# Cross-attention with a routed feed-forward layer on one core: who does the last sums and the places, and which attention steps are written out

### Which function is being tuned?

```python
x = x + xattn(layernorm(x), ctx, ctx, W_q, b_q, W_k, b_k, W_v, b_v, W_o, b_o, mask)
# feed-forward on xn = layernorm(x):
proj = einsum('bsd,ed->bse', xn, Wp)
gate_scores = einsum('bsd,ed->bse', l2norm(proj), l2norm(sim_matrix)) / temperature
top_v, top_i = top_k(gate_scores, 2)
gate_probs = softmax(top_v)
comb = sum(one_hot(top_i, 8) * gate_probs[..., None], axis=-2)
h = gelu(einsum('bsd,edf->ebsf', xn, W1) + b1)          # W1: 8 x 128 x 512
eo = einsum('ebsf,efd->ebsd', h, W2) + b2
x = x + einsum('ebsd,bse->bsd', eo, comb)
```

### What does the change do?

- The attention steps that were in loops are written out on TensorE, ScalarE, VectorE and GpSimd (the loop of the engine that issues the transfers stays).
- The places are computed on VectorE within its part of each tile; the numbers are kept in float32 until then, where they were int32.
- The scatters between the first tiles are three tiles apart (tiles 7 to 28), where they were two (7 to 21).
- All sums run on VectorE; ScalarE weights nothing and GpSimd sums nothing.
- The results of the two late chunks are loaded by halves: SP brings the first choice (k = 0) of both, ScalarE's queue the second. Chunks 0 and 1 are stored ahead of that, and the last chunk is stored in two halves from two queues.

```diff
-        def on_pool(b):
-            return b >= EARLY and b % 8 in POOL_OF_8
...
-        def store(eng, c):
-            eng.wait_ge(sum2, summed_before(CH * (c + 1), False))
-            eng.wait_ge(pool_sum2, summed_before(CH * (c + 1), True))
-            eng.dma_start(out[c * CH:(c + 1) * CH, :, :].rearrange("t p d -> p t d"), x2[:, c * CH:(c + 1) * CH, :]
-                          ).then_inc(stored, 16)
+        def late_results(eng, k):
+            all_returned(eng, N_TILES)
+            for c in range(PART // CH, NB // CH):
+                eng.dma_start(ys[:, c, k, :, :], res[c, k]).then_inc(y_loaded[c], 16)
+        def store(eng, a, n=CH):
+            eng.wait_ge(sum2, a + n)
+            eng.dma_start(out[a:a + n, :, :].rearrange("t p d -> p t d"), x2[:, a:a + n, :]).then_inc(stored, 16)
...
 # sync
-            all_returned(sp, N_TILES)
-            load_results(sp, PART // CH)
-            for c in range(LATER, NB // CH):
-                store(sp, c)
-            sp.wait_ge(stored, 16 * (NB // CH))
+            for c in range(EARLY // CH):
+                store(sp, c * CH)
+            late_results(sp, 0)
+            for c in range(EARLY // CH, NB // CH - 1, 2):
+                store(sp, c * CH)
+            store(sp, NB - CH, CH // 2)
+            sp.wait_ge(stored, 16 * (NB // CH + 1))
...
 # gpsimd (tensor, scalar and vector in the same way)
-            steps(pool, step, 0, 15, 5, 13)
+            for J in range(0, 16):
+                step(J, J)
...
             def give_back(j, m):
                 r = m % FRING
-                if has(j, 1, N_TILES):
-                    places(j + 1, m + 1)
...
-                elif j in (7, 9, 11, 13):
-                    k = (7, 9, 11, 13).index(j)
+                elif j in (7, 10, 13, 16):
+                    k = (j - 7) // 3
...
-                elif j in (15, 17, 19, 21):
-                    k = j // 2 - 7
+                elif j in (19, 22, 25, 28):
+                    k = (j - 19) // 3
...
-            for c in range(NB // CH):
-                mine = [b for b in range(c * CH, (c + 1) * CH) if on_pool(b)]
-                pool.wait_ge(weighted, TOPK * summed_before(CH * (c + 1), True))
-                for b in mine:
-                    nc.gpsimd.tensor_tensor(x2[:, b, :], ys[:, c, 0, b % CH, :], x2[:, b, :], ALU.add).then_inc(pool_sum1, 1)
...
 # scalar
-            act.wait_ge(p_step, 3)
-            for c in range(PART // CH):
-                weigh(c)
-            all_returned(act, N_TILES)
-            for c in range(PART // CH + 1, NB // CH):
-                load_results(act, c)
-            for c in range(LATER):
-                store(act, c)
-            act.wait_ge(p_step, 6)
-            for c in range(PART // CH, NB // CH):
-                weigh(c)
+            late_results(act, 1)
+            for c in range(EARLY // CH + 1, NB // CH - 1, 2):
+                store(act, c * CH)
+            store(act, NB - CH // 2, CH // 2)
...
 # vector
+            def places(j, m):
+                r = m % FRING
+                after_dma(dve, returned, j - FRING, r)
+                nc.vector.tensor_tensor(didx[:, r:r + 1], xt[:, r, D:D + 1], skip[:, j:j + 1] if known(j) else
+                                        skip[:, bass.ds(j, 1)], ALU.add).then_inc(FE["didx_ready"], 1)
...
                     nc.vector.tensor_copy(xtT[:, r, :], turned_rows(j + 3, r)).then_inc(FE["xtT_ready"], 1)
+                if has(j, 0, N_TILES):
+                    places(j, m)
...
-                mine = [b for b in range(c * CH, (c + 1) * CH) if b >= EARLY and not on_pool(b)]
+                mine = range(max(EARLY, c * CH), (c + 1) * CH)
```

More of the change, by code:

```diff
@@ L65, in xattn_moe_kernel @@
     EARLY = 11
-    LATER = 3
-    POOL_OF_8 = (2, 5, 7)
     assert NB % 4 == 0 and PART % 4 == 0 and max(PART_TILES) + AHEAD <= PTT
@@ L94, in xattn_moe_kernel @@
         iota_p = sb("iota_p", [P, 1])
-        dests = sb("dests", [P, NB, TOPK], i32)
+        dests = sb("dests", [P, NB, TOPK])
         fill = sb("fill", [P, ROW])
@@ L192, in xattn_moe_kernel @@
         again = sb("again", [P, P])
-        skip = sb("skip", [P, TT], i32)
+        skip = sb("skip", [P, TT])
         didx = sb("didx", [P, FRING], i32)
@@ L213, in xattn_moe_kernel @@
         pace = sb("pace", [P, 6, 416])
-        def on_pool(b):
-            return b >= EARLY and b % 8 in POOL_OF_8
-        def summed_before(b, pool):
-            return sum(on_pool(n) == pool for n in range(b))
         ps_s = est.enter_context(nc.psum_tensor("ps_s", [P, 4, 512], f32))
@@ L261, in xattn_moe_kernel @@
         y_loaded = [sem(f"y_loaded{c}") for c in range(NB // CH)]
-        sum1, sum2, weighted, pool_sum1, pool_sum2, stored = (
-            sem(n) for n in ("sum1", "sum2", "weighted", "pool_sum1", "pool_sum2", "stored"))
+        sum1, sum2, stored = (sem(n) for n in ("sum1", "sum2", "stored"))
         def after_y(eng, c):
@@ L446, in _ @@
                            allow_small_or_imprecise_dtypes=True).then_inc(consts, 1)
-            nc.gpsimd.iota(dests[:, :, :], [[P, NB], [NTOK, TOPK]], base=0, channel_multiplier=1).then_inc(consts, 1)
-            nc.gpsimd.iota(fill[:, D:D + 1].bitcast(i32), [[1, 1]], base=SKIP, channel_multiplier=0).then_inc(filled, 1)
+            nc.gpsimd.iota(dests[:, :, :], [[P, NB], [NTOK, TOPK]], base=0, channel_multiplier=1,
+                           allow_small_or_imprecise_dtypes=True).then_inc(consts, 1)
+            nc.gpsimd.memset(fill[:, D:D + 1], float(SKIP)).then_inc(filled, 1)
             pool.wait_ge(consts, N_CONSTS)
@@ L463, in destinations @@
                 settled(pool)
-                nc.gpsimd.tensor_copy(rows[:, r, :, :, D:D + 1].rearrange("p s k o -> p (s k o)").bitcast(i32), pair(dests, J)
+                nc.gpsimd.tensor_copy(rows[:, r, :, :, D:D + 1].rearrange("p s k o -> p (s k o)"), pair(dests, J)
                                       ).then_inc(E["dest_ready"], 1)
@@ L604, in between @@
                     destinations(NP - 1, NP - 1)
-                elif j in (15, 17, 19, 21):
-                    k = j // 2 - 7
+                elif j in (19, 22, 25, 28):
+                    k = (j - 19) // 3
                     scatter(NP - 1, NP - 1, k // TOPK, k % TOPK)
                     spread(9 + k)
[L609 to L614, removed]
-            for c in range(NB // CH):
-                mine = [b for b in range(c * CH, (c + 1) * CH) if on_pool(b)]
-                pool.wait_ge(weighted, TOPK * summed_before(CH * (c + 1), True))
-                for b in mine:
-                    nc.gpsimd.tensor_tensor(x2[:, b, :], ys[:, c, 0, b % CH, :], x2[:, b, :], ALU.add).then_inc(pool_sum1, 1)
-                for b in mine:
-                    pool.wait_ge(pool_sum1, summed_before(b + 1, True))
-                    nc.gpsimd.tensor_tensor(x2[:, b, :], ys[:, c, 1, b % CH, :], x2[:, b, :], ALU.add).then_inc(pool_sum2, 1)
+            steps(pool, give_back, 0, N_TILES - 1, LOOPED + 9, N_TILES - 2, FRING, between)
         @block.tensor
@@ L969, in _ @@
             pe.wait_ge(wpt_copied, 2)
-            steps(pe, step, 1, 15, 5, 14)
+            for J in range(1, 16):
+                step(J, J)
             after(pe, E["k_ready"], 16)
@@ L1270, in _ @@
             act.wait_ge(zeroed, 1)
-            steps(act, step, 1, 15, 5, 14)
+            for J in range(1, 16):
+                step(J, J)
             values_out(15, 15)
@@ L1637, in second_sum @@
             def second_sum(b):
-                dve.wait_ge(sum1, summed_before(b + 1, False))
+                dve.wait_ge(sum1, b + 1)
                 nc.vector.scalar_tensor_tensor(x2[:, b, :], ys[:, b // CH, 1, b % CH, :], p2[:, b:b + 1], x2[:, b, :],
@@ L1845, in _ @@
             dve.wait_ge(zeroed, N_ZEROS)
-            steps(dve, step, 0, 15, 6, 13)
+            for J in range(0, 16):
+                step(J, J)
             chosen_sums(12, 12)
@@ L1874, in _ @@
             dve.wait_ge(tab_ready, 3)
+            dve.wait_ge(skip_ready, 1)
             dve.wait_ge(wpt_copied, 2)
@@ L1890, in between @@
                     dve.wait_ge(tab_ready, 5)
+                    dve.wait_ge(skip_ready, 2)
             steps(dve, tile, 1, N_TILES, LOOPED, N_TILES - EARLY - 1, FRING, between)
```

### What did one profiled run look like?

One profiled execution on the slowest core, in us unless ns is written; L12 is line 12 of the kernel. 1 busy time (PEld: TensorE's weight loads), 2 busy tenths in 40 slices (PEclk: granted clock), 3 DMA queues, 4 the chain that ended last, 5 costly groups with the idle time before them and its releaser, 6 DMA issues.

```text
span 376.0 us, 14240 instructions
## 1 busy us (share of the span) xinstructions
PE 342.3 (91%) x3584; PEld 288.8 (77%) x3585; DVE 306.0 (81%) x972; ACT 290.3 (77%) x847; POOL 271.9 (72%) x506
## 2 busy tenths in 40 slices
PE   7899999999999999999998899999999999999900
PEld 3467777777777777777776699999889999999900
DVE  6778999999999999999999787786556666668884
ACT  4899999999999999999987857665556666666621
POOL 7532487777777877777755468899888878687773
PEclk9999999999999999999999999999999999999965
DMA  3122123321331211120000212222232222249247
GB/s 93 45 82 80 32 72 102 102 64 61 103 97 63 59 44 44 52 72 22 22 25 30 68 45 74 67 68 72 74 86 80 76 71 70 70 133 285 62 117 218
DMA packets 42567, 29.16 MB, mean 78 GB/s; under 512 B 5443, under 2 KB 39311, under 8 KB 42528
## 3 DMA queue, kind: packets, MB, share of 16 engines
q1 hardware_dynamic: 34992, 18.60, 18.3%
q0 software_dynamic: 4320, 8.53, 6.8%
q10 hardware_dynamic: 3216, 1.57, 1.5%
HBM read 17.53 MB, written 11.62 MB: 78 GB/s over the span
## 4 chain that ended last, share of the span: by engine, by line
PE 54%; DVE 22%; issue 10%; POOL 4%; ACT 3%; DMA 3%; DVEq 2%; POOLq 0%; SPq 0%; ACTq 0%
PE ps_s L774 14%; PE ps_s L785 14%; PE ps_t L665 6%; PE ps_o L676 5%; PE ps_s L649 4%; DVE sums L1373 4%; DVE mx L1356 3%; PE ps_s L639 3%; DVE rows L1441 2%; PE ps_t L767 2%; PE ps_x L696 2%; DVE pr L1366 2%; DMA ys<-results 1%; DVE x L1395 1%; DVE st L1405 1%
## 5 line engine op out<-in xcount | busy, mean ns | idle before, releaser
L590 POOL DMA_INDIRECT results<-eo,didx x71 | 70.7, 996 | 19.8 <-issue 13.2
L457 POOL DMA_INDIRECT lists<-rows,slots x64 | 66.7, 1042 | 17.8 <-issue 16.4
L785 PE MATMUL ps_s<-w2s,hT 128*128 x568 | 75.8, 277 | 0.1
L774 PE MATMUL ps_s<-xtT,w1c 128*128 128x128 f32 x568 | 75.5, 276 | 0.0
L1091 ACT ACTIVATE pT<-ps_t 77x512 f32<-77x512 f32 x128 | 73.8, 594 | 0.9 <-PE ps_t L665 0.9
L665 PE MATMUL ps_t<-identf,pr 128*77 128x128 f32 x512 | 72.7, 275 | 0.4 <-ACT pT L1091 0.3
L785 PEld LDWEIGHTS ps_s<-w2s,hT 128*128 128x128 f32 x568 | 69.1, 192 | 0.8 <-issue 0.4
L1189 ACT ACTIVATE w1c<-w1s 128x512 f32 x71 | 44.7, 630 | 31.9 <-PE ps_s L774 29.4
L774 PEld LDWEIGHTS ps_s<-xtT,w1c 128*128 128x128 f32 x568 | 69.0, 192 | 0.1
L1725 DVE TENSOR_TENSOR h<-ps_s,b1T 128x512 f32<-128x512 f32 x71 | 49.1, 691 | 19.4 <-PE ps_s L774 18.7
L665 PEld LDWEIGHTS ps_t<-identf,pr 128*77 128x77 f32 x512 | 58.6, 147 | 6.8 <-issue 4.6
(11 more groups left out here) (220 smaller groups left out, 621.3 us busy)
## 6 DMA issues: line engine op xcount, KB each, us to landing
xt<-lists SPq DMA_DIRECT2D x71, 66.0 KB, 1.9
ys<-results SPq DMA_DIRECT2D x14, 256.0 KB, 4.0
xin<-in_x_dram SPq DMA_DIRECT2D x16, 128.0 KB
w1s<-in_L_ffn_W_dram SPq DMA_DIRECT2D x8, 256.0 KB
w2s<-in_L_ffn_W_dram SPq DMA_DIRECT2D x8, 256.0 KB
out_dram<-x SPq DMA_DIRECT2D x5, 256.0 KB, 6.0
cin<-in_ctx_dram SPq DMA_DIRECT2D x16, 77.0 KB
results<-eo,didx POOLq DMA_INDIRECT x71, 2.4
```

The costliest lines, as they stand in the source:

```text
L457: nc.gpsimd.indirect_dma_start(lists, bass.IndirectOffsetOnAxis(ap=slots[:, r, s * TOPK + k:s * TOPK + k + 1], axis=0), rows[:, r, s, k, : ...
L590: nc.gpsimd.indirect_dma_start(results, bass.IndirectOffsetOnAxis(ap=didx[:, r:r + 1], axis=0), eo[:, r, :], None, bounds_check=TOPK * NTO ...
L774: last = nc.tensor.matmul(ps_s[:, r, c * P:(c + 1) * P], w1c[:, r, c * P:(c + 1) * P], xtT[:, r, :], start=True, stop=True)
L785: last = nc.tensor.matmul(ps_s[:, 2 + r, 0:D], hT[:, r, c * P:(c + 1) * P], w2s[:, bass.ds(e + c * D, D)], start=(c == 0), stop=(c == FC - 1))
```

### What were the times without the change?

| | |
|---|---|
| median of 3 runs | 378.99 us (378.09 to 379.06) |
| the profiled execution | 377.77 us, its span 376.0 us |
| busy share of the span | PE 91%, DVE 81%, ACT 77%, POOL 72% |
| granted TensorE clock, mean | 0.978 |
| chain that ended last | PE 54%, DVE 22%, issue 10%, POOL 4%, ACT 3%, DMA 3% |

### What did the forecast say?

It took TensorE to bound the tile stage, VectorE and ScalarE together attention, and a chain the tail. Its terms, -0.9 + 0.4 - 0.8 - 0.8 - 1.2 = -3.3 us, gave 375.7 us, range 372.6 to 378.6.

### Did it help?

Run time went down by 2.4%.

The changed kernel takes 369.59 us (median of 4 runs, 369.09 to 369.69) against 378.90 us before: a ratio of 0.9756, 95% interval 0.9739 to 0.9773, or 9.3 us less. The profiled execution takes 369.09 us, its span is 367.3 us against 376.0.

What follows compares the result with a forecast made beforehand.

Steps and rivals of the forecast that it cites:

- bound by TensorE: Tile stage: TensorE was said to set its time, with gaps in VectorE there.
- The 0.4 us for VectorE: Tile stage, last eleven tiles: VectorE, nearly full, takes over the places; 0.4 us added.
- where 0.8 us was expected: Tile stage: GpSimd computes no place ahead of each scatter, so the last scatter starts about 0.8 us sooner.
- 0.8 us was expected up to the last sum: Tail: sixteen late sums cost 4.9 us against 3.5, but half run within a former 5.05 us wait; 0.8 us sooner.
- Another 1.2 us: Tail: two chunks stored early and a halved last store take 1.2 us off 5.7 us behind the last sum.
- 0.9 us forecast: Attention: writing out the loops gives back about 0.1 us for each of eight to ten pairs, 0.9 us in all.
- The strongest way to the other side: Thirteen earlier batches delay late sums, halves land no sooner, places delay tile-stage bias sums: together 380.5 us; slower had chance 0.11.

### Why was the prediction wrong about the size?

The change gave 9.3 us where 3.3 were forecast. The span of the profiled execution became 8.7 us shorter, and the two traces split it so: 1.7 us until the first tile, 3.1 in the 70 tiles, 3.9 in the tail.

**Tile stage: the main miss.** The prediction said that TensorE bounds this stage, that the places (a row's number plus a skip value, 0.19 us each on GpSimd) would cost 0.4 us on VectorE in the last eleven tiles, and that GpSimd would only start the last scatter 0.8 us sooner. In fact the stage became 3.1 us shorter. Before, TensorE stood idle for rows between tiles 24 and 32, and those eight tiles took 18.92 us against 15.17 after. The row buffers were given free by GpSimd's places; GpSimd took 4.83 us for two tiles and a scatter of list rows while TensorE did two tiles in 3.79, and fell behind until loads came late. The step that failed is "bound by TensorE", taken from the steady tiles for the whole stage, and pricing the places by their 0.19 us and by who waits at the very end, not by what they set free. With places on GpSimd and scatters two tiles apart, as before, and all else changed, the stage was 3.3 us longer again (ratio 0.9831 against 0.9756). With the places alone on GpSimd 1.4 us were back; with the scatters alone two tiles apart, none, though GpSimd still took 4.50 us for a round. So moving the places is the cause and takes away all of the wait; the wider spacing adds nothing to it, though by itself, with places on GpSimd, it takes 1.9 of the 3.3 us. The change of the numbers from int32 to float32 went with the places in these runs and was not tried alone.

The 0.4 us for VectorE had about the right size in the wrong place: the last thirty tiles took 56.88 us before and after, while the first fifteen, where attention is written out, take 32.6 us with the places on VectorE and 32.25 in the two kernels that had them on GpSimd. (With attention in loops they take 32.1 and 31.95, so the written-out attention lengthens the first tiles as well.) The last scatter came only 0.2 us sooner in relation to the last tile, where 0.8 us was expected.

**Tail: the other half, for another reason than forecast.** 0.8 us was expected up to the last sum: the sixteen late sums were to cost 1.4 us more on VectorE alone, and the loads by halves to let half of them run in what had been a wait, which is about 2.2 us by these two numbers. Another 1.2 us was expected behind the last sum, from two chunks stored earlier and the last one stored in two halves. The first number came true, the last sum ends 0.75 us sooner after the last scatter (10.96 us against 11.71), but by luck: the first late chunk was there only 1.1 us sooner (6.6 us behind the last scatter against 7.7), and the sums cost only 0.3 us more (4.3 us against 4.0). (The prediction read 3.5 us for the sums and 5.7 us behind them since it took 370.29 for the end of the last sum, which is 370.75; 4.0 and 5.2 are right.) Sixteen sums on VectorE alone took 0.27 us each; ten, most of them beside GpSimd's, 0.4. The Trainium skill, "SBUF — State Buffer", section "Who interferes with whom", says that a VectorE instruction with two SBUF inputs contends with a GpSimd instruction that reads SBUF; the traces agree, 1.13 us for four sums alone against 1.00 us for two beside GpSimd's.

Behind the last sum 2.9 us were gained, and storing the last chunk in two halves is not the reason: with it stored whole the ratio is 0.9762 against 0.9756, and 2.7 us lie behind the last sum instead of 2.3. The Trainium skill, "DMA: Bandwidth & Descriptors", section "Issuing engines are not separate DMA queues", says that starting transfers from several engines saves only the time to start them; the 0.4 us that the halves gained there in the trace, 0.1 us from tile 70 to the end, is in line with it. The step that failed is the reading that the time behind the last sum (5.7 us in the prediction, 5.2 in fact) was the stores. The stores had landed at 373.2 of 376.0 us, and what ended last, at 375.8, was GpSimd's closing drain (the instruction that ends when the engine is through), some 5 us behind GpSimd's last sum. Why it takes so long no run shows. Moving GpSimd's sums away lets that drain run out unseen beside the sums of VectorE. This is shown from both sides: with the tail of before put back the drain again ends 2.5 us behind the stores (ratio 0.9836), and one memset of 0.3 us on GpSimd behind the last sum, with nothing else changed, puts the end 3.2 us behind the stores (ratio 0.9805). Of the rest of the tail, the two early stores are worth 1.3 us in the trace from tile 70 to the end and 0.5 us by the ratio, which is not resolved.

**Attention: right mechanism, size at the end not resolved.** 0.1 us a pair, 0.9 us in all, was forecast from two pairs that were already written out, 12.45 us each against 12.53 in the loops. Those two are not typical, since one takes 12.71 us in either kernel; the eight pairs that the change writes out went from 12.53 to 12.29 us each, and to 12.29 to 12.41 in the eight kernels without loops. With the loops put back on all engines they took 100.21 us again, with a loop on VectorE alone 99.23, which is within the spread of the kernels without loops (98.35 to 99.26). Which engines' loops cost the time was not tried further. What of it reaches the end is 0.9 us by the ratios (0.9780 against 0.9756, with intervals that overlap) and 1.4 us by the spans of the two traces: near the 0.9 us forecast, though the sample it came from was poor.

**The strongest way to the other side** did not come: the thirteen earlier batches on VectorE were over at 360.4, and the late results came at 360.7.

The main cause of the 9.3 us is thus GpSimd in two roles: its lag in the first half of the tile stage, which held back TensorE's loads (3.1 us net), and its long drain, which stood last at the end (about 2.4 us by the trace before). The loops (0.9 to 1.4 us) and the rest of the tail (about 1.5 us) come behind. The kernels with one part taken back do not add up to 9.3 us: by their ratios it is 2.8 for places and spacing, 3.0 for the tail and 0.9 for the loops, 6.7 together. The intervals of these ratios reach 0.6 to 1.4 us to either side; whether the other 2.6 us are noise or the parts helping each other is open.

### What carries over to other kernels?

For every instruction that an engine gives up, ask what its completion sets free, a buffer above all, and look for the stretch in which that engine falls behind; a stage's steady rows hide it. Before pricing the end of a kernel by its last store, read which engine's closing instruction ends last, and, if one closes slowly as GpSimd did here, try giving it its last work early. A sample of two steps of a pipeline just behind its filling is not its period.

### What did the runs show of the hardware that was not expected?

- GpSimd's drain at the program's end is over 4.9 to 5.2 us behind its last instruction, in all eleven traces: 5.2 behind a 128x128 sum (370.6 to 375.8), 4.9 behind a memset of 128x240 that waits for the last sum (366.0 to 370.9), 4.9 behind the memset that follows its last scatter (355.3 to 360.2). VectorE's ends with its last instruction to within 0.1 us (370.75 and 370.8 before, 365.0 and 365.05 after).
- A loop of two attention pairs a turn on VectorE alone cost nothing that stands out at the end (ratio 0.9750 against 0.9756), though VectorE is busy for 96% of the time there (113.1 of the 118 us from 60 to 178 us).
